# Six slots for expert tile loads, three for second-layer weights: how far ahead a load queue runs in a mixture-of-experts stage

## The chip, the cores and the metric

The kernel runs on one core of one Trainium2 chip. The metric is device time in microseconds (us) for one execution; lower is better. Engines are named as in the profile: PE (TensorE) for matmuls, DVE (VectorE), ACT (ScalarE), POOL (GpSimd) and SP (SyncE), which here does nothing but issue DMAs and wait.

## What is computed

An audio model's three parts on 128 sequences of 750 x 32 samples: patches of 16 samples at stride 8 become S = 92 tokens of D = 128 values (T = 128 x 92 = 11776 tokens); one attention layer with 8 heads; and a mixture of 8 experts, two per token, which is the part that the change touches. All of it is fp32. Cut to this part, with h1 the tokens after attention:

```python
t = layernorm(h1)                               # (11776, 128)
gates = softmax(t @ Wr + br)
top_vals, top_idx = top_k(gates, 2)
top_vals = top_vals / top_vals.sum(-1)
for e in range(8):
    h = relu(t @ W1[e] + b1[e])                 # 128 -> 512
    y = h @ W2[e] + b2[e]                       # 512 -> 128
    out = out + combine[:, e:e + 1] * y         # weight of expert e for this token, mostly 0
return h1 + out
```

## The kernel before

**Stages.** The first computes tokens and attention, the second adds the attention output, normalises, picks the two experts and scatters each token's row (128 values, the row number of its result, its weight) into `sorted_dram`, where rows of one expert lie together. The third is the expert stage, the fourth adds the two results of each token to `h1`. Each engine has a program of its own; they meet through semaphores.

**The expert stage** works on `TILES` = 53 tiles of `TT` = 512 rows, each of one expert. In which rows a tile begins and which expert it has is in two small tables (`wherei`, `whosei`) in SBUF, computed at run time; SP reads them with `value_load`. fp32 products are made of three matmuls of fp32r halves (`three`, L304: high x high, high x low, low x high), so a 128 x 512 x 128 product is three matmuls of 512 columns. Per tile:

- SP loads the rows into `tin` (260 KB), both halves of the first-layer weights into `w1t` (2 x 256 KB), the bias column into `b2t`, and the second-layer weights into `w2t` (512 KB). The weights come from SBUF, where all experts' halves lie.
- PE turns the rows (`turn_tile`, L1498, four transposes); ACT and DVE make the high and low half (`x_h`, `x_l`).
- PE does four parts of the first layer (`first_layer`, f = 0 to 3), ACT and DVE apply relu and split each (`hid_h` L900, `hid_l` L1205), and PE does four parts of the second layer (`second_layer`), which add up in one PSUM bank.
- ACT adds the bias (`yT`, L905), PE turns the result back (`turn_y`, L1523), DVE multiplies with the row's weight (`ytok`, L1214), and POOL scatters it with four indirect DMAs (L690) to `y_dram`. The rows' goals are read from the tile's own slot of `tin`, so that a slot is free only when its scatter has landed (semaphores `y_out`).

**Order on PE.** The work is laid out by hand over two tiles. Step n is: first layer of tile n part 0; second layer of n-1 part 2; first 1; second of n-1 part 3; first 2; turn of tile n+1; second of n part 0; first 3; turn back of n-1; second of n part 1.

**Order on SP.** One queue, in which each instruction waits for its turn. `load_tile(n, i, q)` (L470) waits until the scatter of the tile that last used the slot has landed. `load_w2` (L463) waits on `part_done`, the count of second-layer parts; `load_w1` (L453) on `hid_done`, the count of first-layer parts. Before the stage SP loads both weights of tiles 0 and 1, then tiles 0 and 1. Step n of SP is `load_tile(n + 2)`, `load_w2(n + 1)`, `load_w1(n + 2)`. `tin` has `XRING` = 4 slots, `w1t` and `w2t` two each.

**Loops.** `tiles` (L346) writes out the first `XRING` tiles, loops with a body of `XRING` tiles (11 rounds), and writes out the last six.

Of the kernel before, what the change touches and what calls it, by code (L numbers as in the profile page):

```python
# [7 lines left out]
F32 = mybir.dt.float32  # L8
F32R = mybir.dt.float32r
# [3 lines left out]
P = 128  # L13
# [3 lines left out]
D = 128  # L17
H, E = 8, 64
NE, FF = 8, 512
FC = FF // P  # L20
# [28 lines left out]
TR = TT // P  # L49
ROOM = T + TT  # L50
TILES = 2 * T // TT + NE - 1
# [4 lines left out]
Y_ROWS = 2 * T + (NE + SPARE) * TT  # L56
FIN = 4
MOST = T // TT
XRING = 4
WB = FC * 2 * D  # L60
SETUP = 11
assert 2 * T % TT == 0 and T % CT == 0 and GT <= 512 and HH * S == GT and H * S * D == S * H * D
# [2 lines left out]
def at_least(eng, sem, value):  # L65

    if isinstance(value, int) and value <= 0:
        return
    eng.wait_ge(sem, value)
# [14 lines left out]
def build(nc, x, tok_w, tok_b, wq, wk, wv, wlt, wr, br, w1, b1, w2, b2, out):  # L84
# [8 lines left out]
    with ExitStack() as ctx, nc.allow_non_contiguous_dma("biases once"):  # L93
        def sb(name, shape, dt=F32, stack=ctx):
            return stack.enter_context(nc.sbuf_tensor(name, shape, dt))

        def sem(name):
            return ctx.enter_context(nc.semaphore(name))
# [14 lines left out]
        w2s = sb("w2s", [P, NE, WB], F32R)  # L113
# [104 lines left out]
        third = ExitStack()  # L218
        tin = sb("tin", [P, XRING, TR, ROWW], stack=third)
        w1t = sb("w1t", [D, 2, 2, FF], F32R, stack=third)  # L220
        w2t = sb("w2t", [P, 2, WB], F32R, stack=third)
        b2t = sb("b2t", [D, XRING], stack=third)
        x_h = sb("x_h", [D, 2, TT], F32R, stack=third)
        x_l = sb("x_l", [D, 2, TT], F32R, stack=third)
# [57 lines left out]
        table, pads_in, spares_in = (sem(n) for n in ("table", "pads_in", "spares_in"))  # L282

        tile_in = [sem(f"tile_in{i}") for i in range(XRING)]
        w1_in, w2_in = ([sem(f"{n}{i}") for i in (0, 1)] for n in ("w1_in", "w2_in"))
        xt_done, xh_kept, xl_kept = (sem(n) for n in ("xt_done", "xh_kept", "xl_kept"))
        hid_done, hidh_kept, hidl_kept, part_done = (sem(n) for n in ("hid_done", "hidh_kept", "hidl_kept", "part_done"))
        yT_kept, yt_done, ytok_kept = (sem(n) for n in ("yT_kept", "yt_done", "ytok_kept"))
        y_out = [sem("y_out0"), sem("y_out1")]
# [14 lines left out]
        def three(dst, wh, wl, vh, vl, start, stop):  # L304

            mm(dst, wh, vh, start=start, stop=False)  # L306
            mm(dst, wh, vl, start=False, stop=False)  # L307
            return mm(dst, wl, vh, start=False, stop=stop)  # L308
# [37 lines left out]
        def tiles(eng, step):  # L346

            for n in range(XRING):
                step(n, 0, n)
            with eng.Fori(1, (TILES - 2) // XRING) as i:  # L350
                for q in range(XRING):
                    step(XRING * i + q, i, q)
# [33 lines left out]
        def _(sp):  # L386
# [66 lines left out]
            def load_w1(n, q):  # L453

                e = sp.value_load(whosei[0:1, bass.ds(n, 1)], min_val=0, max_val=NE - 1)
                at_least(sp, hid_done, FC * (n - 1))
                for half, src in ((0, w1_h), (1, w1_l)):
                    sp.dma_start(w1t[:, q % 2, half].bitcast(F32),
                                 src[:, bass.ds(e * FF, FF)].bitcast(F32)).then_inc(w1_in[q % 2], 16)
                at_least(sp, yT_kept, n - XRING + 1)  # L460
                sp.dma_start(b2t[:, q % XRING:q % XRING + 1], b2T[:, bass.ds(e, 1)]).then_inc(w1_in[q % 2], 16)

            def load_w2(n, q):  # L463

                e = sp.value_load(whosei[0:1, bass.ds(n, 1)], min_val=0, max_val=NE - 1)
                at_least(sp, part_done, FC * (n - 1))
                sp.dma_start(w2t[:, q % 2].bitcast(F32), w2s[:].rearrange("p e n -> p (e n)")[:, bass.ds(e * WB, WB)].bitcast(F32)
                             ).then_inc(w2_in[q % 2], 16)

            def load_tile(n, i, q):  # L470

                row = sp.value_load(wherei[0:1, bass.ds(n, 1)], min_val=0, max_val=SORTED_ROWS - TT)
                at_least(sp, y_out[q % 2], 16 * TR * (2 * i + q // 2 - 1))
                sp.dma_start(tin[:, q], sorted_dram[bass.ds(row, TT), :].rearrange("(p r) w -> p r w", p=P)
                             ).then_inc(tile_in[q], 16)

# [6 lines left out]
            for n in (0, 1):  # L483
                load_w1(n, n)
                load_w2(n, n)
            sp.wait_ge(pads_in, 16 * NE)
            sp.wait_ge(spares_in, 16 * SPARE)
            for half in (0, 1):
                sp.wait_ge(scattered[half], 16 * 2 * RT * ((NCH + 1 - half) // 2))
            load_tile(0, 0, 0)  # L490
            load_tile(1, 0, 1)

            def tile(n, i, q):
                if not isinstance(n, int) or n + 2 < TILES:
                    load_tile(n + 2, i + (q + 2) // XRING, (q + 2) % XRING)
                if not isinstance(n, int) or 2 <= n + 1 < TILES:
                    load_w2(n + 1, q + 1)
                if not isinstance(n, int) or n + 2 < TILES:
                    load_w1(n + 2, q + 2)

            tiles(sp, tile)
            for half in (0, 1):
                sp.wait_ge(y_out[half], 16 * TR * ((TILES + 1 - half) // 2))
# [739 lines left out]
        def _(pe):  # L1243
# [257 lines left out]
            def first_layer(n, i, q, f):  # L1501
                b = q % 2
                if f == 0:
                    at_least(pe, xl_kept, n + 1)
                    at_least(pe, w1_in[b], 48 * (2 * i + q // 2 + 1))
                at_least(pe, hidl_kept, FC * (n - 1) + f + 1)
                high, low = (w1t[:, b, half, f * P:(f + 1) * P] for half in (0, 1))
                three(hid_ps[f][:], high, low, x_h[:, b], x_l[:, b], True, True).then_inc(hid_done, 1)

            def second_layer(n, i, q, f):  # L1510
                b = q % 2
                if f == 0:
                    at_least(pe, yT_kept, n - 1)
                    at_least(pe, w2_in[b], 16 * (2 * i + q // 2 + 1))
                at_least(pe, hidl_kept, FC * n + f + 1)
                high, low = (w2t[:, b, (2 * f + half) * D:(2 * f + half + 1) * D] for half in (0, 1))
                three(y_ps[b][:], high, low, hid_h[:, f], hid_l[:, f], f == 0, f == FC - 1).then_inc(part_done, 1)

            def turn_y(m, b):
# [8 lines left out]
            def tile(n, i, q):  # L1528
                now, past_i, past_q = is_tile(n), i if q else i - 1, (q - 1) % XRING
                if now:  # L1530
                    first_layer(n, i, q, 0)
                if is_tile(n - 1):
                    second_layer(n - 1, past_i, past_q, 2)
                if now:
                    first_layer(n, i, q, 1)
                if is_tile(n - 1):
                    second_layer(n - 1, past_i, past_q, 3)
                if now:
                    first_layer(n, i, q, 2)
                if is_tile(n + 1):  # L1540
                    turn_tile(n + 1, i, q + 1)
                if now:
                    second_layer(n, i, q, 0)
                    first_layer(n, i, q, 3)
                if is_tile(n - 1):
                    turn_y(n - 1, past_q % 2)
                if now:
                    second_layer(n, i, q, 1)
# [24 lines left out]
```

## Time and profile before

| what | value |
|---|---|
| median of 3 runs | 1882.02 us (1876.79 to 1886.24) |
| the profiled execution | 1880.06 us |
| its span in the trace | 1878.3 us |
| PE busy over the span | 1603.6 us, 85% |
| DVE, ACT, POOL busy | 1173.8, 1033.5, 766.2 us |
| instructions | 34091 |

The trace is of one execution. Its time in a view counts from the span's start. A row of the timeline gives start, duration, engine, line, operation, output and input; in brackets the idle time of the engine before it and what ended that. PEld is the load of weights into PE, beside the matmuls. Matmuls overlap in PE's pipeline, so the distance between starts says more than the duration. DMA issues stand under the engine that issues them (SPq). The chain is followed back from the last instruction to whatever released it each time.

### The profile page before, as it was taken

The page shows a single profiled execution, that of the slowest core. Times are in us where ns is not written, and L with a number is a line of the kernel's source. Part 1 is how long each engine was busy: PE and PEld are TensorE (multiplying, and loading weights), DVE is VectorE, ACT ScalarE, POOL GpSimd, SP SyncE. Part 2 cuts the span into 40 slices and gives each one's busy share as a digit, 9 for nine tenths or more (in the row PEclk, how much of TensorE's full clock was granted, in tenths as well). Part 3 has the DMA queues.
Part 4 walks back from the last instruction along what each step waited for, and adds up shares of the span by engine and source line. Part 5 has one row for each costly group of instructions (what it writes and reads, how often), then busy time and mean ns, then how long its engine had stood idle before and what let it go on. Part 6 is the DMA issues. An engine that isn't in the chain of part 4 may idle for free.

```text
span 1878.3 us, 34091 instructions
## 1 busy us (share of the span) xinstructions
PE 1603.6 (85%) x8684; PEld 1281.7 (68%) x8684; DVE 1173.8 (62%) x2860; ACT 1033.5 (55%) x2207; POOL 766.2 (41%) x884
## 2 busy tenths in 40 slices
PE   6689999999999999999877887887848888888840
PEld 4567888887888878887666666676636666667630
DVE  3568888888888888888465554545525455555532
ACT  2467777877778777777443433333314444444420
POOL 1443333333233333333474444344434445545455
PEclk8899999999999999999898888878859999999985
DMA  2312222222222222223733433443245566556658
GB/s 75 116 45 89 78 83 78 70 88 87 74 80 74 84 88 72 82 81 122 266 135 129 168 132 129 148 149 129 79 141 188 189 205 213 199 201 214 204 176 305
DMA packets 126439, 247.32 MB, mean 132 GB/s; under 512 B 23856, under 2 KB 75200, under 8 KB 123456
## 3 DMA queue, kind: packets, MB, share of 16 engines
q1 hardware_dynamic: 103952, 204.37, 31.0%
q0 software_dynamic: 15008, 34.34, 5.6%
q10 hardware_dynamic: 7440, 8.15, 1.2%
q8 instruction: 17, 0.28, 0.1%
q14 instruction: 22, 0.18, 0.0%
HBM read 100.78 MB, written 90.43 MB: 102 GB/s over the span
## 4 chain that ended last, share of the span: by engine, by line
PE 50%; issue 18%; DVE 8%; DMA 7%; POOL 7%; another core or an unknown queue 3%; ACT 3%; SPq 2%; DVEq 0%; POOLq 0%; ACTq 0%
PE bank L306 10%; PE bank L308 8%; PE bank L307 8%; PE bank L1330 5%; PE bank L1260 4%; PE bank L1358 3%; PE bank L1392 3%; DMA w2t<-w2s 3%; POOL y_scratch L690 2%; DMA y_scratch<-ytok,tin 2%; PE bank L1407 2%; POOL rstdA L563 1%; PE bank L1251 1%; DVE total L1005 1%
## 5 line engine op out<-in xcount | busy, mean ns | idle before, releaser
L556 POOL TENSOR_TENSOR prob<-expo,inv 92x368 f32<-92x368 f32 x256 | 204.8, 800 | 518.8 <-DVE inv L1015 518.8
L690 POOL DMA_INDIRECT y_scratch<-ytok,tin x212 | 202.9, 957 | 227.5 <-DVE ytok L1214 152.9
L1205 DVE SCALAR_TENSOR_TENSOR hid_l<-bank,hid_h 128x512 fp32r<-128x512 f32 x212 | 146.3, 691 | 186.4 <-ACT hid_h L900 118.7
L838 ACT ACTIVATE aT_h<-bank 128x512 fp32r<-128x512 f32 x184 | 109.4, 599 | 239.8 <-PE bank L1392 154.8
L900 ACT ACTIVATE hid_h<-bank 128x512 fp32r<-128x512 f32 x212 | 126.3, 598 | 203.1 <-PE bank L308 157.0
L1058 DVE TENSOR_TENSOR aT_l<-bank,aT_h 128x512 fp32r<-128x512 f32 x184 | 126.5, 691 | 150.0 <-ACT aT_h L838 96.1
L663 POOL DMA_INDIRECT sorted_scratch<-trow,posi x184 | 179.8, 977 | 55.8 <-issue 55.8
L1330 PE MATMUL bank<-z,xnT 128*92 128x368 f32 x512 | 201.6, 475 | 0.0
L1039 DVE TENSOR_TENSOR w2s<-bank,w2s 128x368 fp32r<-128x368 f32 x256 | 136.8, 535 | 69.2 <-ACT w2s L793 69.1
L1010 DVE TENSOR_REDUCE peak<-bank 92x4 f32<-92x368 f32 x256 | 136.1, 532 | 68.5 <-PE bank L1330 65.7
L784 ACT ACTIVATE expo<-cent 92x368 f32<-92x368 f32 x256 | 129.9, 508 | 73.8 <-DVE cent L1020 65.8
L1028 DVE TENSOR_TENSOR probT_l<-bank,probT_h 92x368 fp32r<-92x368 f32 x256 | 135.0, 527 | 22.6 <-ACT probT_h L770 22.6
L749 ACT ACTIVATE z<-bank 128x368 f32<-128x368 f32 x256 | 122.0, 477 | 34.5 <-PE bank L308 32.1
L306 PE MATMUL bank<-aT_h,wlt_h 128*128 128x512 f32 x184 | 92.7, 504 | 55.5 <-issue 28.5
L1020 DVE TENSOR_TENSOR cent<-bank,peak 92x368 f32<-92x368 f32 x256 | 137.4, 537 | 1.1
L1005 DVE TENSOR_REDUCE total<-expo 92x4 f32<-92x368 f32 x256 | 133.8, 523 | 5.9 <-ACT expo L784 5.9
L1392 PE MATMUL bank<-ident,arow 128*128 128x128 f32 x736 | 134.1, 315 | 2.5 <-DMA hch<-h_scratch 1.9
L1392 PEld LDWEIGHTS bank<-ident,arow 128*128 128x128 f32 x736 | 105.9, 162 | 42.1 <-issue 16.4
L793 ACT ACTIVATE w2s<-bank 128x368 fp32r<-128x368 f32 x256 | 121.5, 475 | 18.1 <-PE bank L308 15.2
L815 ACT ACTIVATE val<-bank 128x368 f32<-128x368 f32 x256 | 119.7, 468 | 20.9 <-PE bank L308 20.8
L1358 PE MATMUL bank<-ident,prob 92*92 92x92 f32 x1024 | 124.3, 244 | 6.1 <-POOL prob L556 6.1
L306 PE MATMUL bank<-hid_h,w2t 128*128 128x512 f32 x212 | 93.8, 442 | 38.4 <-DMA w2t<-w2s 30.0
(190 smaller groups left out, 4093.8 us busy)
## 6 DMA issues: line engine op xcount, KB each, us to landing
ax_scratch<-val SPq DMA_DIRECT2D x64, 736.0 KB, 3.5
arow<-ax_scratch SPq DMA_DIRECT2D x23, 2048.0 KB
w2t<-w2s SPq DMA_DIRECT2D x53, 512.0 KB
tin<-sorted_scratch SPq DMA_DIRECT2D x53, 260.0 KB
w1t<-w_h SPq DMA_DIRECT2D x53, 256.0 KB
w1t<-w_l SPq DMA_DIRECT2D x53, 256.0 KB
xin<-in_x_dram SPq DMA_DIRECT2D x32, 372.0 KB
yin<-y_scratch SPq DMA_DIRECT2D x46, 256.0 KB, 4.6
```

The source lines that it names most:

```text
L306: mm(dst, wh, vh, start=start, stop=False)
L307: mm(dst, wh, vl, start=False, stop=False)
L308: return mm(dst, wl, vh, start=False, stop=stop)
L556: nc.gpsimd.tensor_tensor(prob[:, k % 2], expo[:, k % 2], inv[:, k % 2].unsqueeze(2).to_broadcast([S, HH, S]), ALU.mult).then_inc(prob_kep ...
L663: pool.indirect_dma_start(out=sorted_dram, out_offset=bass.IndirectOffsetOnAxis(ap=posi[:, q, choice, r:r + 1], axis=0), in_=trow[:, q, ch ...
L690: pool.indirect_dma_start(out=y_dram, out_offset=bass.IndirectOffsetOnAxis(ap=tin[:, b, r, D:D + 1].bitcast(I32), axis=0), in_=ytok[:, b % ...
L1005: V.tensor_reduce(total[:, ks % 2], expo[:, ks % 2], AX_X, ALU.add).then_inc(total_kept, 1)
L1020: V.tensor_tensor(cent[:, k % 2], sc, peak[:, k % 2].unsqueeze(2).to_broadcast([S, HH, S]), ALU.subtract).then_inc(cent_kept, 1)
L1205: V.scalar_tensor_tensor(hid_l[:, f], hid_ps[f][:], 0.0, hid_h[:, f].bitcast(F32), ALU.max, ALU.subtract).then_inc(hidl_kept, 1)
L1330: mm(score_ps[k % 2][0:S, 0:GT], xnT[:, q, b * S:(b + 1) * S], z[:, q, b, half * HH:(half + 1) * HH, :], start=True, stop=True).then_inc(s ...
L1358: ins = nc.tensor.transpose(probT_ps[kt % 2][0:S, m * S:(m + 1) * S], prob[:, kt % 2, m], ident[0:S, 0:S])
L1392: ins = nc.tensor.transpose(turn_ps[j % TURNS][:, r * P:(r + 1) * P], arow[q][:, r, j * P:(j + 1) * P], ident[:])
```

## The change

`XRING` goes from 4 to 6, so `tin`, `b2t` and the semaphores `tile_in` have six slots and the loop has a body of six tiles (7 rounds, after six tiles written out). `w2t` and its semaphores get three slots. Tile loads are issued for tile n+3 instead of n+2, second-layer weights for n+2 instead of n+1, and they stand ahead of the tile load in SP's step. One more load of each stands before the stage. Waits change with the sizes. `w1t` stays at two slots, two tiles ahead.

```diff
-XRING = 4
+XRING = 6
+WRING = 3
...
-        w2t = sb("w2t", [P, 2, WB], F32R, stack=third)
+        w2t = sb("w2t", [P, WRING, WB], F32R, stack=third)
...
-        w1_in, w2_in = ([sem(f"{n}{i}") for i in (0, 1)] for n in ("w1_in", "w2_in"))
+        w1_in = [sem("w1_in0"), sem("w1_in1")]
+        w2_in = [sem(f"w2_in{i}") for i in range(WRING)]
...
             def load_w2(n, q):
 
                 e = sp.value_load(whosei[0:1, bass.ds(n, 1)], min_val=0, max_val=NE - 1)
-                at_least(sp, part_done, FC * (n - 1))
-                sp.dma_start(w2t[:, q % 2].bitcast(F32), w2s[:].rearrange("p e n -> p (e n)")[:, bass.ds(e * WB, WB)].bitcast(F32)
-                             ).then_inc(w2_in[q % 2], 16)
+                at_least(sp, part_done, FC * (n - WRING + 1))
+                sp.dma_start(w2t[:, q % WRING].bitcast(F32), w2s[:].rearrange("p e n -> p (e n)")[:, bass.ds(e * WB, WB)].bitcast(F32)
+                             ).then_inc(w2_in[q % WRING], 16)
 
             def load_tile(n, i, q):
 
                 row = sp.value_load(wherei[0:1, bass.ds(n, 1)], min_val=0, max_val=SORTED_ROWS - TT)
-                at_least(sp, y_out[q % 2], 16 * TR * (2 * i + q // 2 - 1))
+                at_least(sp, y_out[q % 2], 16 * TR * (XRING // 2 * (i - 1) + q // 2 + 1))
...
             for n in (0, 1):
                 load_w1(n, n)
                 load_w2(n, n)
+            load_w2(2, 2)
...
             load_tile(0, 0, 0)
             load_tile(1, 0, 1)
+            load_tile(2, 0, 2)
 
             def tile(n, i, q):
-                if not isinstance(n, int) or n + 2 < TILES:
-                    load_tile(n + 2, i + (q + 2) // XRING, (q + 2) % XRING)
-                if not isinstance(n, int) or 2 <= n + 1 < TILES:
-                    load_w2(n + 1, q + 1)
+                if not isinstance(n, int) or 3 <= n + 2 < TILES:
+                    load_w2(n + 2, q + 2)
+                if not isinstance(n, int) or n + 3 < TILES:
+                    load_tile(n + 3, i + (q + 3) // XRING, (q + 3) % XRING)
                 if not isinstance(n, int) or n + 2 < TILES:
                     load_w1(n + 2, q + 2)
...
-                    at_least(pe, w1_in[b], 48 * (2 * i + q // 2 + 1))
+                    at_least(pe, w1_in[b], 48 * (XRING // 2 * i + q // 2 + 1))
...
-                    at_least(pe, w2_in[b], 16 * (2 * i + q // 2 + 1))
+                    at_least(pe, w2_in[q % WRING], 16 * (XRING // WRING * i + q // WRING + 1))
```

## Rows read from the trace of the kernel before

**Rows 1.** Timeline of PE, first transpose of tiles 1, 2, 3 and 52

```profile
1402.76 0.41 PE L1498 MATMUL bank<-ident,tin 128*128 128x128 f32 x1
...
1409.37 0.27 PE L1498 MATMUL bank<-ident,tin 128*128 128x128 f32 x1
...
1415.83 0.27 PE L1498 MATMUL bank<-ident,tin 128*128 128x128 f32 x1
...
1794.96 0.33 PE L1498 MATMUL bank<-ident,tin 128*128 128x128 f32 x1 [0.32 <-DMA tin<-sorted_scratch]
```

**Rows 2.** Stretches: window, us; PE, PEld, DVE, ACT, POOL busy; PEclk, DMA share, GB/s

```profile
1402.76:1794.96 392.20, 347.68 (x1630) 270.19 (x1628) 203.07 (x306) 183.58 (x307) 188.56 (x197) 0.99 0.59 200
200.00:800.00 600.00, 593.30 (x3516) 484.59 (x3515) 492.28 (x1201) 471.34 (x1087) 191.06 (x231) 1.00 0.23 80
```

**Rows 3.** Chain that ended last, in a steady tile: start, us, what

```profile
1596.27 0.96 POOL y_scratch L690
...
1597.53 2.23 DMA y_scratch<-ytok,tin
1599.94 0.35 SPq L474
...
1600.99 2.82 DMA w2t<-w2s
```

**Rows 4.** Waits of PE, 1402 to 1795 us: total us, times, longest

```profile
PE bank L306 <- DMA w2t<-w2s: 30.0, 34, 1.3
PE bank L1498 <- DMA tin<-sorted_scratch: 6.2, 9, 1.6
...
PE bank L306 <- DVE hid_l L1205: 3.6, 6, 1.0
```

**Rows 5.** Waits of SP, the same stretch

```profile
SPq L474 <- DMA y_scratch<-ytok,tin: 84.4, 44, 6.0
```

**Rows 6.** Timeline of all engines but PEld, 1606.8 to 1610.1 us

```profile
1606.86 0.40 PE L306 MATMUL bank<-x_h,w1t 128*128 128x512 f32 x1
1607.09 0.40 PE L307 MATMUL bank<-x_l,w1t 128*128 128x512 f32 x1
1607.30 0.69 DVE L1214 TENSOR_TENSOR ytok<-bank,tin 128x512 f32<-128x512 f32 x1
...
1608.80 0.95 POOL L690 DMA_INDIRECT y_scratch<-ytok,tin  x1 [2.72 <-DVE ytok L1214]
...
1610.06 0.96 POOL L690 DMA_INDIRECT y_scratch<-ytok,tin  x1 [0.31 <-issue]
```

**Rows 7.** Timeline of SP's DMA issues, a steady tile and a busy one

```profile
1599.94 0.35 SPq L474 DMA_DIRECT2D tin<-sorted_scratch  x1
1600.99 0.51 SPq L467 DMA_DIRECT2D w2t<-w2s  x1
1602.26 0.48 SPq L458 DMA_DIRECT2D w1t<-w_h  x1
...
1603.53 0.54 SPq L461 DMA_DIRECT2D b2t<-b2T  x1
...
1663.78 0.35 SPq L474 DMA_DIRECT2D tin<-sorted_scratch  x1
...
1670.65 0.34 SPq L474 DMA_DIRECT2D tin<-sorted_scratch  x1
```

**Rows 8.** Chain that ended last, after the turn of tile 52

```profile
1795.61 0.89 issue
...
1799.27 0.90 issue
```

**Rows 9.** DMA view, 200 to 840 us, then the instruction row of 1470 to 1785 us

```profile
DMA packets 38688, 51.01 MB, mean 80 GB/s; under 512 B 1259, under 2 KB 38688, under 8 KB 38688
...
q1 hardware_dynamic: 38688, 51.01, 22.9%
...
q14 instruction: 1, 0.01, 0.0%
```

More of the change, by code:

```diff
@@ L1513, in second_layer @@
                     at_least(pe, yT_kept, n - 1)
-                    at_least(pe, w2_in[b], 16 * (2 * i + q // 2 + 1))
+                    at_least(pe, w2_in[q % WRING], 16 * (XRING // WRING * i + q // WRING + 1))
                 at_least(pe, hidl_kept, FC * n + f + 1)
-                high, low = (w2t[:, b, (2 * f + half) * D:(2 * f + half + 1) * D] for half in (0, 1))
+                high, low = (w2t[:, q % WRING, (2 * f + half) * D:(2 * f + half + 1) * D] for half in (0, 1))
                 three(y_ps[b][:], high, low, hid_h[:, f], hid_l[:, f], f == 0, f == FC - 1).then_inc(part_done, 1)
```

## The prediction

> **What bounds the kernel now.** I read the stages first. The expert stage runs from the turn of tile 1 at 1402.76 us to the turn of tile 52 at 1794.96 us [rows 1]: 392.2 us for 51 tiles, **7.69 us a tile**. Over this stretch PE is busy for 347.7 of 392.2 us at a granted clock of 0.99, DVE for 203, ACT for 184 and POOL for 189 [rows 2]. No engine is full, so something is waited for; the first stage shows what full looks like, 593.3 us of 600 [rows 2].
>
> What a tile costs when nothing is waited for can be read at the start of the stage: the turns of tiles 1, 2 and 3 begin at 1402.76, 1409.37 and 1415.83 us [rows 1], so 6.61 and **6.46 us** apart. Both hold the full work of a tile (24 matmuls of 512 columns, eight transposes), and the second is the first one wholly without the slow matmuls of the stage's start. They run before any transfer of the result of an earlier tile is waited for.
>
> Then the chain of waits, for one steady tile [rows 3]: POOL issues the last of four scatters of a tile's result, it lands 2.23 us later, SP issues the tile load (L474), then issues the second-layer weights, those take 2.82 us to arrive, and PE starts the second layer. This repeats through the whole stage. The waits agree: PE waited for `w2t` 34 times, 30.0 us in total, and for `tin` 6.2 us [rows 4]; weight loads that stood just before show more of the same idle time. On SP the wait that recurs is L474, the tile load, for the scatter: 84.4 us in 44 tiles [rows 5]. The weight load isn't late because its buffer is late. It is late because it is queued on SP behind a tile load whose slot isn't free: with four slots and loads two ahead, the load of tile n+2 waits until tile n-2 is scattered, and the weights of n+1 stand behind it.
>
> **The change, part by part.**
>
> *Tile loads.* In step n SP now loads tile n+3 into a ring of six, so it waits for the scatter of n-3, not n-2: one whole step more. What a scatter needs after `ytok` is kept: 0.81 us to the first issue, 1.26 us from issue to issue [rows 6], so 3.78 us to the fourth, and 2.23 us to land [rows 3]: 6.82 us. `ytok` of n-3 is kept early in step n-1: 1607.98 us against the step's first matmul at 1606.86, 1.1 us in [rows 6]. At 6.46 us a step it has landed 1.1 + 6.8 - 6.5 = 1.4 us into step n. SP comes to this load only behind the second-layer wait below, which ends some 2.8 us into the step (four blocks of three matmuls, 0.70 us each by the 0.23 us from matmul to matmul [rows 6]), and behind that load's issue. So the wait of L474 goes to nothing, with over 2 us in hand. Before, the scatter of n-2 landed 1.4 us into step n+1, with two issues and a landing of 2.82 us to come before PE's second layer, five blocks and a turn (some 4 us) into that step: that is the stall. A tile load now has to land for the turn in step n+2, so a late one has two steps.
>
> *Second-layer weights.* Loads of n+2 instead of n+1, three buffers, and ahead of the tile load in SP's queue. The wait is for the second layer of n-1, as before in absolute terms. Behind this wait stand the tile load and the first-layer weights of n+2. The first needs to arrive two steps later; the second waits itself for the first layer of tile n, at the end of the step, so nothing is held. The weights have a step and a half for their 2.82 us. The 30.0 us of PE's wait go, and the 6.2 us with them.
>
> *What is late next.* SP itself. Its stretch per tile without the wait is (392.2 - 84.4) / 51 = **6.04 us** [rows 1, 5]. Its order inside a tile is seen in [rows 7]: tile load, second-layer weights 1.05 us later, first-layer weights 1.27 us after that, `b2t` another 1.27 us later. The change adds nothing to a tile: same five transfers, same three reads of a table. 6.04 is under 6.46, by only 0.4 us. SP's worst tiles, 1663.78 to 1670.65, took 6.87 us nearly without a wait [rows 7]. But after the change SP is ahead of PE by a step, so a slow tile is made good in the next ones. POOL needs 0.81 + 4 x 1.26 = 5.85 us a tile with the idle time behind the last issue [rows 6], also under 6.46. ACT and DVE have 184/51 = 3.6 and 203/51 = 4.0 us. The DMA engines' share of 0.59 at 7.69 us [rows 2] is 0.70 at 6.46, short of full. DMAs in flight beside each other may slow one another; their landings are not on the path by then.
>
> *Residue.* PE also waited 3.6 us for `hid_l` [rows 4], 0.07 us a tile. I keep that, as nothing in the change touches it: 6.53 us a tile. Bounds: 6.46 below, and above SP's 6.87 in every tile. I take 6.53 because 6.46 is what PE does and SP's mean, not its worst, sets what it can deliver. 51 x (7.69 - 6.53) = 59.2 us gained.
>
> *Start.* A third load of second-layer weights now stands on SP ahead of the first tile load, and the chain there runs through SP's issues. One such load takes 1.27 us of SP [rows 7]. Nothing covers it: PE idles. It also puts 512 KB more in front of the tile. Bounds: 1.27 and 1.27 + 2.82 (if the tile's transfer had to queue behind the whole of it) [rows 3]. I take 1.3, nearest to the issue, since now too a 512 KB load stands immediately before. The third tile load comes after the first two and delays nobody.
>
> *End.* Tile 52's second-layer weights are late now: the chain has stalls of 0.89 and 0.90 us between the last turn and the last scatter [rows 8]. They go: 1.8 us. The rest of the tail (POOL's last eight scatters, the last stage) is untouched.
>
> *Unrolling.* Seven rounds of six replace eleven of four, each engine's loop overhead falls by four rounds, and code grows. Cost taken as nothing: see the fourth rival.
>
> **Sum.** Profiled execution 1880.06 us (span 1878.3 and 1.8 us around it). -59.2 + 1.3 - 1.8 = -59.7, so 1820.4. The median of the runs, 1882.02, is 2.0 us above the profiled one: **1822 us**.
>
> **Rivals.**
>
> 1. *SP becomes the bound.* For it: only 0.4 us of room, table reads and issues that take longer in some tiles, and its worst tile at 6.87 us. Against it: the mean of 6.04 includes those tiles. If all took 6.87: 51 x 0.82 = 41.8 gained, less 1.3, plus 1.8: 1882.0 - 42.3 = **1840**.
>
> 2. *Half the wait comes back in another place.* The scatters, three weight transfers and the tile load now overlap at will, and a landing that is twice as long, or a chain through `ytok`'s two buffers, stops PE again. For it: the share of 0.70. Against it: every such landing has a step or more of slack. A period half-way, 7.1 us: 51 x 0.59 = 30.1, with -0.5 for the ends: **1851**.
>
> 3. *It doesn't do what it says*: the part_done wait, now first in SP's step, holds the other loads as the scatter did. Then the period stays at 7.69 and the ends add 1.3: **1883**, no change. Against it: that wait ends 2.8 us into a step by PE's own order, and what stands behind it isn't due before the step after next.
>
> 4. *Slower: the code of a round no longer stays in the engines' instruction memory.* PE issues 32 matmuls and 32 weight loads a tile (1630 in 51 tiles [rows 2]), so 256 a round now and 384 then, waits not counted. If each turn back fetched code, seven rounds would pay for it; it decides for slower when a round loses over 59.7/7 = 8.5 us. At 10 us: 1822 + 70 = **1892**. Against it: from 1470 to 1785 us, ten rounds, there is one instruction packet [rows 9]; and from 200 to 840 us, where a round of the first-stage loop (two of 32 groups, in some 850 us, so 53 us) holds 3516 x 53/600 = 311 matmuls and as many loads, every one of 38688 packets is on q1, the data queue: none fetches code [rows 2, 9]. A round of over 600 instructions stays resident on PE.
> The Trainium skill, Runtime: NRT & Kernel Launch, section Instruction fetch mechanics, gives 2048 instructions to PE and 512 to the other engines in blocks of 256, and says that a taken branch outside the current window "forces a DMA fetch of the target page before execution can continue". By that rule PE's round fits and the rival falls; the trace agrees for PE. For the others the rule leaves a doubt if a round spans three blocks, which no row here settles.
>
> **How the numbers follow.** Forecast 0.77, rival 1 0.10, rival 2 0.07, rival 3 0.03, rival 4 0.03. A measurement of this kernel tells some 0.5% (9.4 us) from no change: faster 0.94, same 0.03, slower 0.03. Range: below, 6.46 us a tile and no cost at the start give 1882.0 - 62.7 - 1.8 = 1817.5, and the runs differ by 5 us from their median, so 1812. Above, it takes in rivals 1 and 2: 1853. Outside lie rivals 3 and 4 and the tails, under 0.15.
>
> **What would show it.** Right: turns of tiles 6.5 us apart; PE's wait for `w2t` near zero; L474's wait for the scatter near zero, SP waiting instead for PE (L467 and L458); PE busy for over 0.97 of the stage; the first turn 1.3 us later. Wrong: SP never waiting in steady state (rival 1); PE waiting for `w1t`, `tin` or `w2t` (rival 2); L467's wait as long as L474's was and PE's `w2t` wait unchanged (rival 3); instruction packets once a round (rival 4). A granted clock that falls in this stage would break the sum too; it stood at 0.99.

## The result, and the profile after

The changed kernel takes **1898.05 us** (median of 11 runs, 1888.5 to 1902.28) against 1882.54 for the kernel before in the same comparison: a ratio of 1.0069 [1.0047, 1.0091]. It is slower by 0.7%, where 1822 us was predicted. Its profiled execution took 1903.87 us.

What the prediction said about the wait did come true. On SP the tile load (now L476) no longer waits for a scatter at all. The waits of PE and of SP in the expert stage, 1402 to 1840 us, in the kernel after (line, releaser, total us, times, longest):

```profile
PE bank L1527 <- ACT yT L909: 21.4, 9, 4.3
PE bank L308 <- DVE hid_l L1209: 12.6, 7, 6.7
PE bank L308 <- DVE x_l L1205: 12.6, 6, 3.8
PE bank L308 <- issue: 10.9, 6, 3.7
```

```profile
SPq L469 <- PE bank L310: 23.5, 13, 4.0
...
SPq L469 <- remote: 20.7, 7, 4.4
```

Against [rows 4, 5]: the 30.0 us of `w2t`, the 6.2 us of `tin` and the 84.4 us of L474 are gone. SP now waits for PE. But PE has four waits of 57.5 us in sum that were small or absent before (`hid_l` had 3.6 us), and all are for ACT, DVE or nothing that the profile shows. They are few and long: up to 6.7 us, where those of before were at most 1.6 us.

The turns of tiles show where they lie. Timeline of PE in the kernel after, first transposes of a tile:

```profile
1404.92 0.73 PE L1502 MATMUL bank<-ident,tin 128*128 128x128 f32 x4
...
1541.16 0.60 PE L1502 MATMUL bank<-ident,tin 128*128 128x128 f32 x4
1547.62 0.60 PE L1502 MATMUL bank<-ident,tin 128*128 128x128 f32 x4
1554.08 0.60 PE L1502 MATMUL bank<-ident,tin 128*128 128x128 f32 x4
1560.71 0.60 PE L1502 MATMUL bank<-ident,tin 128*128 128x128 f32 x4
1574.28 0.60 PE L1502 MATMUL bank<-ident,tin 128*128 128x128 f32 x4
1580.73 0.60 PE L1502 MATMUL bank<-ident,tin 128*128 128x128 f32 x4
...
1817.47 0.60 PE L1502 MATMUL bank<-ident,tin 128*128 128x128 f32 x4
```

Tiles of 6.46 us stand beside one of 13.57 us (1560.71 to 1574.28). In the stage there are 13 such tiles, of 10.1 to 15.3 us, two to five apart; together they are 80.1 us over 6.46 each. From tile 1 to tile 52 it is 412.55 us, **8.09 us a tile** where [rows 1] had 7.69: the 62.7 us that 51 tiles of 6.46 us would have given came, and 83.1 us were lost on top.

Here is the inside of one stall. Timeline of all engines in the kernel after:

```profile
1557.68 0.39 PE L310 MATMUL bank<-x_h,w1t 128*128 128x512 f32 x1
...
1559.08 0.39 PE L310 MATMUL bank<-x_h,w1t 128*128 128x512 f32 x1
...
1559.82 0.60 ACT L904 ACTIVATE hid_h<-bank 128x512 fp32r<-128x512 f32 x1 [2.95 <-issue]
...
1560.48 0.40 PE L310 MATMUL bank<-x_h,w1t 128*128 128x512 f32 x1
...
1561.01 0.96 POOL L694 DMA_INDIRECT y_scratch<-ytok,tin  x1 [0.30 <-issue]
...
1562.28 0.95 POOL L694 DMA_INDIRECT y_scratch<-ytok,tin  x1 [0.30 <-issue]
1562.46 0.40 PE L310 MATMUL bank<-x_h,w1t 128*128 128x512 f32 x1
1562.63 0.01 SPq L460 DMA_DIRECT2D w1t<-w_h  x1
1563.42 0.00 SPq L460 DMA_DIRECT2D w1t<-w_l  x1
1563.54 0.96 POOL L694 DMA_INDIRECT y_scratch<-ytok,tin  x1 [0.30 <-issue]
1565.63 0.00 SPq L463 DMA_DIRECT2D b2t<-b2T  x1
1565.69 0.60 ACT L904 ACTIVATE hid_h<-bank 128x512 fp32r<-128x512 f32 x1 [5.27 <-remote]
...
1567.20 1.11 PE L1527 MATMUL bank<-ident,yT 128*128 128x128 f32 x4 [4.35 <-ACT yT L909]
...
1568.54 0.63 PE L309 MATMUL bank<-hid_l,w2t 128*128 128x512 f32 x1
1568.96 0.63 PE L310 MATMUL bank<-hid_h,w2t 128*128 128x512 f32 x1
1569.39 0.63 PE L308 MATMUL bank<-x_h,w1t 128*128 128x512 f32 x1
```

The four rows of PE's L310 with `w1t` end the four first-layer groups of one tile. ACT's evictions of them (`hid_h`) wait for nothing but PE. In the kernel before, such an eviction begins 0.43 us (the median of 212) after its group's last matmul has started. Here the first begins 2.1 us after (1557.68 to 1559.82) and the second **6.6 us** after (1559.08 to 1565.69); the third and fourth follow behind it, 6.6 and 5.5 us late. The trace's records of the semaphores say the same: PE's count of first-layer groups rises at 1565.67, 1566.49 and 1566.65 us, while PE has ended no group since 1562.86. PE runs out of operands behind its matmul of 1562.46 and stands for 4.35 us, for a `yT` that ACT makes only behind the late evictions. SP is slow at the same time and without a wait in the records: from the second half of `w1t` to `b2t` takes it 2.21 us. In a tile without a stall the same step takes 0.62 us, by SP's issues:

```profile
1585.56 0.02 SPq L460 DMA_DIRECT2D w1t<-w_h  x1
1585.62 0.48 SPq L460 DMA_DIRECT2D w1t<-w_l  x1
1586.24 0.51 SPq L463 DMA_DIRECT2D b2t<-b2T  x1
```

So no engine is busy with the missing work, and PE waits for no transfer; PE's signals come late. What runs all the while is POOL. Its scatters (L694), in the kernel after:

```profile
1554.70 0.96 POOL L694 DMA_INDIRECT y_scratch<-ytok,tin  x1 [2.75 <-DVE ytok L1218]
...
1558.49 0.96 POOL L694 DMA_INDIRECT y_scratch<-ytok,tin  x1 [0.30 <-DVE ytok L1218]
1559.75 0.96 POOL L694 DMA_INDIRECT y_scratch<-ytok,tin  x1 [0.30 <-issue]
```

Eight follow one another 1.26 us apart, from 1554.70 to 1563.54: the next tile's `ytok` was there before the last tile's scatters were through, so the pause between two tiles' scatters is 0.30 us. The late signal gets through at 1565.69, 1.2 us after the last of the eight has ended.

Each of the 13 long tiles begins 0.5 to 1.7 us after the first scatter behind a short pause, and every short pause up to the last long tile has such a tile behind it. The pause was 0.30 us in eight of the 13 cases and 0.56 to 1.2 us in the other five; everywhere else up to there it was at least 2.5 us. In the kernel before it was 2.6 to 3.1 us (POOL's timeline in four steady tiles, 1570 to 1597 us, which the scatters of [rows 3] end).

Late signals stand in the trace of before as well, but few and shorter: there 3 of 212 evictions begin more than 2 us after their group's last matmul, here 53. All three begin 1.0 to 1.2 us after the last of a tile's four scatters has ended. This is one of them, in the kernel before (PE's and ACT's rows are 2.60 us apart):

```profile
1652.26 0.40 PE L308 MATMUL bank<-x_h,w1t 128*128 128x512 f32 x1
...
1652.66 0.96 POOL L690 DMA_INDIRECT y_scratch<-ytok,tin  x1 [0.30 <-issue]
...
1654.86 1.67 ACT L900 ACTIVATE hid_h<-bank 128x512 fp32r<-128x512 f32 x3 [2.84 <-PE bank L308]
```

The clock followed. In the stall above the matmuls behind the gap are 0.42 us apart, not 0.23: the lower of TensorE's two levels, 1.2 GHz (the granted clock is 0.50 from 1567 to 1572 us), after 4.35 us in which PE did nothing. Stretches of the kernel after (columns as in [rows 2]), then of the kernel before:

```profile
1402.00:1824.00 422.00, 365.19 (x1655) 289.71 (x1654) 203.09 (x311) 179.94 (x311) 191.47 (x200) 0.93 0.55 188
...
1650.00:1700.00 50.00, 39.47 (x177) 31.64 (x176) 22.02 (x34) 19.55 (x34) 23.15 (x25) 0.88 0.54 182
```

```profile
1650.00:1700.00 50.00, 43.86 (x208) 33.71 (x207) 25.84 (x39) 23.51 (x41) 25.73 (x27) 1.00 0.61 205
```

A mean of 0.93 of full speed over 422 us is 29.5 us of full speed missing, at most what the clock cost. Of PE's waits 54.0 us lie between the turns of tiles 1 and 52; the 29.1 us that then remain of the 83.1 fit that.

### The profile page after: what moved, and what is told of

Same layout as the page of the kernel before. It is cut to its first block, busy times and chain, and to the rows that moved or that the text cites. A ratio compares the mean times of both kernels' runs of the same rounds, so it can differ in the third digit from the quotient of the medians.

```text
span 1902.1 us, 34002 instructions
## 1 busy us (share of the span) xinstructions
PE 1615.7 (85%) x8684; PEld 1297.5 (68%) x8684; DVE 1171.4 (62%) x2860; ACT 1027.1 (54%) x2207; POOL 766.7 (40%) x884
## 4 chain that ended last, share of the span: by engine, by line
PE 61%; issue 15%; DVE 8%; POOL 5%; another core or an unknown queue 4%; ACT 3%; DMA 2%; SPq 1%; DVEq 0%; POOLq 0%; ACTq 0%
PE bank L308 13%; PE bank L310 12%; PE bank L309 11%; PE bank L1334 5%; PE bank L1264 4%; PE bank L1396 3%; PE bank L1362 3%; PE bank L1411 2%; POOL rstdA L567 1%; PE bank L1527 1%; PE bank L1502 1%; PE bank L1255 1%; DVE total L1009 1%; PE bank L1286 1%
## 5 line engine op out<-in xcount | busy, mean ns | idle before, releaser
L694 POOL DMA_INDIRECT y_scratch<-ytok,tin x212 | 202.9, 957 | 250.1 <-DVE ytok L1218 165.8
L774 ACT ACTIVATE probT_h<-bank 92x368 fp32r<-92x368 f32 x256 | 119.4, 466 | 0.3
```

Source lines behind the costliest of these rows:

```text
L694: pool.indirect_dma_start(out=y_dram, out_offset=bass.IndirectOffsetOnAxis(ap=tin[:, b, r, D:D + 1].bitcast(I32), axis=0), in_=ytok[:, b % ...
```

## The experiments

Twelve kernels, the first four on one chip, the next four on a second, the last four on a third. The chips differ (the kernel before takes 1877, 1887 and 1875 us on them), so compare by the ratios, which are to the kernel before on the same chip. In the expectations theory A is that POOL's scatters in a row delay the signals, with theories B (the layout and the longer loop) and C (the second-layer weights two tiles ahead and first in SP's queue) against it. Turns are read as above, from tile 1 to tile 52. The diffs are against the changed kernel unless said otherwise, cut at `...`. In the third, fifth, ninth and twelfth run the last stage also reads rows of another tensor of the same size, so that their output is not the reference's; that edit is not shown.

**Rings and loop alone.** Six and three slots and the loop of six, but loads two and one ahead in the old order.

```diff
...
-                if not isinstance(n, int) or 3 <= n + 2 < TILES:
-                    load_w2(n + 2, q + 2)
-                if not isinstance(n, int) or n + 3 < TILES:
-                    load_tile(n + 3, i + (q + 3) // XRING, (q + 3) % XRING)
+                if not isinstance(n, int) or n + 2 < TILES:
+                    load_tile(n + 2, i + (q + 2) // XRING, (q + 2) % XRING)
+                if not isinstance(n, int) or 2 <= n + 1 < TILES:
+                    load_w2(n + 1, q + 1)
```

> The changed kernel with its six and three slots and its loop of six tiles, but tile loads issued two ahead, second-layer weights one ahead, and in the order of before. Theory A (scatters of one tile that follow the last ones without a pause hold up the signals of PE and the work of SP for some 5 us): the scatter wait on SP's queue comes back, no scatter group follows another without a pause, about 1882 us as before. Theory B (the layout, the longer loop or the additional slots themselves do it): stalls of 4 to 7 us every fourth or fifth tile stay, 1895 us or more.

Measured: 1878.36 us, ratio 0.9997 [0.9966, 1.0028], with the waits of before: 25.7 us for `w2t` in PE's, 79.4 us for the scatter in SP's (1402 to 1740 us). Theory B is out: the layout and the unrolling cost nothing that can be measured here, and the third and fifth run have the same layout and loop at full pace without a stall.

**Tile loads alone three ahead.** Second-layer weights one ahead in two slots; they still stand before the tile load.

```diff
-WRING = 3
+WRING = 2
...
-                    load_w2(n + 2, q + 2)
+                    load_w2(n + 1, q + 1)
```

> The changed kernel with tile loads three ahead, but second-layer weights only one ahead in two slots. Theory A: the queue is free of the scatter wait all the same, tiles run at 6.46 us until scatters bunch, so the stalls of 4 to 7 us come as in the changed kernel, 1890 to 1905 us. Theory C (the second-layer weights two ahead put too much on the queues at once, and that is what holds up PE and SP): no stalls, 6.5 to 6.7 us a tile, 1820 to 1835 us.

Measured: 1880.46 us, 1.0018 [0.9988, 1.0048]. The same picture of 6.46 us tiles and 13 of over 9 us (up to 13.5), 7.96 us a tile. PE has no wait for `w2t` or `tin`. Tile loads three ahead bring the stalls by themselves; theory C is not needed for them. The total is some 10 us less than theory A was given.

**No scatters.** POOL only signals in their place.

```diff
-                        pool.indirect_dma_start(
-                            out=y_dram, ...).then_inc(y_out[b % 2], 16)
+                        nc.gpsimd.sem_inc(y_out[b % 2], 16)
```

> The changed kernel without the scatters of the expert stage: POOL only signals in their place, and the last stage reads other rows of the same size, so the output isn't the reference's. Theory A: no stall at all, turns 6.46 us apart through the whole stage, 1815 to 1825 us. Theories B and C: the scatters aren't the cause, stalls of 4 to 7 us stay, 1885 us or more.

Measured: 1802.62 us, 0.9605 [0.9543, 0.9666]; every tile from the second on takes 6.46 to 6.48 us, no exception. That is the predicted stage, so the rest of the change can carry its period. The total is 12 us under the range that was given; it also holds a shorter end (70.5 us from the turn of tile 52 to the end, against 83.3 in the kernel before).

**A pause between two tiles' scatters.** Before a tile's scatters POOL also waits for the second first-layer group of the tile two later (in POOL's step n it scatters tile n-1).

```diff
+                    if not isinstance(n, int) or n + 1 < TILES:
+                        pool_waits((hid_done, FC * (n + 1) + 2))
```

> The changed kernel in which POOL starts the scatters of a tile only when PE has done the second part of the first layer of the tile two later, some 1 us after they could start, so that POOL can't catch up and bunch them. Theory A in its strict form (only scatters without a pause between two tiles do harm): stalls gone or rare, 6.5 to 6.8 us a tile, 1820 to 1840 us. Theories B and C: nothing changes, 1890 to 1905 us. If the scatters do harm by their number per time and not by a missing pause, stalls stay too, with pauses between the groups.

Measured: **1835.44 us** (1818.98 to 1839.85), 0.9765 [0.9683, 0.9847]; 6.81 us a tile, one of over 9 us. POOL's timeline and the stage in this kernel:

```profile
1560.18 0.96 POOL L696 DMA_INDIRECT y_scratch<-ytok,tin  x1 [0.30 <-issue]
1561.44 0.96 POOL L696 DMA_INDIRECT y_scratch<-ytok,tin  x1 [0.30 <-issue]
1564.33 0.96 POOL L696 DMA_INDIRECT y_scratch<-ytok,tin  x1 [1.92 <-PE bank L310]
```

```profile
1395.92:1749.83 353.91, 342.83 (x1642) 272.07 (x1643) 200.58 (x308) 172.52 (x309) 188.62 (x197) 0.99 0.66 225
```

The same four scatters a tile, the same 0.96 us each, but 1.92 us of rest between two tiles' (the median is 1.95) instead of none: the long stalls go, and the clock stays at 0.99. Late signals don't go altogether: 19 evictions still begin over 2 us after their group. A wait was added and the kernel became 1.5 to 3.2% faster than the kernel before.

**Plain stores.** The same bytes from POOL's queue, to fixed rows.

```diff
-                        pool.indirect_dma_start(
-                            out=y_dram, ...).then_inc(y_out[b % 2], 16)
+                        at = (b * TR + r) * P
+                        pool.dma_start(y_dram[at:at + P, :], ytok[:, b % 2, r]).then_inc(y_out[b % 2], 16)
```

> The changed kernel with each indirect scatter replaced by a plain store of the same 128 rows by POOL's queue to fixed rows; the last stage reads other rows of the same size, so the output isn't the reference's. If any DMA that POOL issues does the harm (its software queue), stalls of 4 to 7 us stay, 1880 us or more. If only the indirect form does it, 1803 to 1815 us as without scatters.

Measured: 1811.31 us, 0.961 [0.9583, 0.9636]. Costliest groups of POOL, then a stretch of 298 us, in this kernel:

```profile
L695 POOL DMA_DIRECT2D y_scratch<-ytok x191 | 102.0, 541 | 230.7 <-DVE ytok L1217 205.0 <-issue 25.8
```

```profile
1402.00:1700.00 298.00, 298.00 (x1469) 243.49 (x1468) 182.12 (x276) 164.21 (x276) 94.44 (x177) 1.00 0.70 239
```

PE is busy for all 298 us, every tile is 6.46 us, and more is moved than before (239 GB/s against 200 in [rows 2]). So it is not the traffic. One of these takes 541 ns of POOL, an indirect one 957 to 960, so POOL rests long between two tiles' stores:

```profile
1505.60 1.60 POOL L695 DMA_DIRECT2D y_scratch<-ytok  x3 [4.32 <-DVE ytok L1217]
```

No run has plain stores in longer rows or without a rest between rows. Whether the kind, the longer hold on POOL or the missing rest matters, this run doesn't tell.

**Even gaps.** Scatter r of a tile waits for first-layer group r+1 of the tile two later.

```diff
+                        if not isinstance(n, int) or n + 1 < TILES:
+                            pool_waits((hid_done, FC * (n + 1) + r + 1))
```

> The changed kernel in which each of the four scatters of a tile waits for one part of the first layer of the tile two later, so that they start 1.4 to 1.9 us apart instead of 1.26, spread over the whole step. If what does harm is many scatters in a row, this is at least as good as a pause between the tiles: 1815 to 1835 us. If a scatter does harm only where no pause of a microsecond or so stands between two tiles (a queue that has to drain), the spread ones, which leave no such pause, come out slower than 1835 us, near the changed kernel's 1898.

Measured: 1845.74 us, 0.9792 [0.9763, 0.9821]; 7.01 us a tile, none over 9, between the two ranges that were given. But the even gaps did not come about: in 30 of 49 tiles (tiles 1 to 49) all four scatters still start under 1.3 us apart, and the median pause before them is 1.92 us. The run is mostly the fourth over again, and it doesn't tell what even gaps would do.

**Rows of eight.** The scatters of every second tile are held until the next tile's `ytok` is kept.

```diff
-                               (ytok_kept, m + 1))
+                               (ytok_kept, m + 2 if (q - 1) % 2 == 0 and (not isinstance(m, int) or m + 1 < TILES) else m + 1))
```

> The changed kernel in which POOL holds the scatters of every even tile until the result of the next is there, so that eight scatters come in a row every second tile. Theory A: a stall in every pair of tiles instead of every fourth or fifth tile, 26 stalls instead of 13, 1930 to 1990 us. If bunching isn't the cause, it stays at 1898 us.

Measured: 1962.63 us, 1.040 [1.0366, 1.0434], in the range that was given. POOL's timeline in this kernel:

```profile
1570.22 0.96 POOL L694 DMA_INDIRECT y_scratch<-ytok,tin  x1 [9.21 <-DVE ytok L1218]
...
1579.07 0.96 POOL L694 DMA_INDIRECT y_scratch<-ytok,tin  x1 [0.30 <-issue]
```

9.13 us a tile, 23 tiles of over 9 us (26 were expected; 13 in the changed kernel), and 85 evictions that begin over 2 us after their group (53 there); 9.21 us of rest ahead of a row don't help. The edit also holds results back: from 1402 to 1740 us DVE waits 4.6 us that the profile puts down to the landing of scatters, which is far from the size of the loss. With the pause of the fourth run this is the theory in both directions: the same scatters, only set otherwise in time, give ratios of 0.9765, 1.0069 and 1.040.

**Even gaps in the kernel before.** The edit of the sixth run, put on the kernel before.

> The kernel before, with scatters spread as in e6_even. Four slots and loads two ahead make the last scatter of a tile a part of the chain, and it comes later by some 1.5 us: theory A, with the stalls of before being none, expects slower than before, 1885 to 1960 us. If the irregular tiles of before (8.4 to 9.5 us) come from bunched scatters too, these go, but the period still rises.

Measured: 2003.48 us, 1.0619 [1.0591, 1.0647], above the range that was given. Waits of PE and of SP there, 1402 to 1740 us:

```profile
PE bank L306 <- DMA w2t<-w2s: 38.0, 30, 1.5
PE bank L1500 <- DMA tin<-sorted_scratch: 34.2, 23, 3.3
```

```profile
SPq L474 <- DMA y_scratch<-ytok,tin: 140.2, 30, 6.7
```

With four slots a later last scatter is on the path of [rows 3] itself: 10.12 us a tile. The hold even closes it to a ring, as the last scatter waits for a group that PE does behind the second-layer weights of its step. No eviction here begins over 2 us after its group. The hold only pays with the slack that the change brings; the two belong together.

**Two indirect and two plain in each tile.** Scatters 0 and 1 stay, stores 2 and 3 go as in the plain run, to rows of their own.

```diff
...
+                        if r < 2:
+                            pool.indirect_dma_start(out=y_dram, ...).then_inc(y_out[b % 2], 16)
+                        else:
+                            at = SPARE_Y + (b * TR + r) * P
+                            pool.dma_start(y_dram[at:at + P, :], ytok[:, b % 2, r]).then_inc(y_out[b % 2], 16)
```

> The changed kernel with two of a tile's four scatters indirect, the other two plain stores to spare rows; the last stage reads other rows of the same size, so the output isn't the reference's. If indirect DMAs issued in a row do the harm, two with two plain ones behind them do none or little: 1808 to 1820 us. If the harm grows with their number alone, half of the 95 us between the changed kernel and the one without scatters stays: 1840 to 1860 us.

Measured: 1812.42 us, 0.966 [0.9616, 0.9705], 6.46 us a tile. Two indirect ones with plain ones after them cost no more than four plain ones (0.961): the harm isn't proportional to their number. The whole row is shorter too, and POOL rests longer than in the run with a pause:

```profile
1501.09 1.00 POOL L696 DMA_INDIRECT y_scratch<-ytok,tin  x1 [3.04 <-DVE ytok L1223]
```

Whether two instead of four or the rest of 3 us does it stays open.

**Second-layer weights one ahead, with the pause.** The second run's kernel with the fourth's edit.

> Tile loads three ahead, second-layer weights one ahead in two slots, and the pause before each tile's scatters of e4_spaced. If the freed scatter wait is all that the change gives, as the even tiles of e2_tiles3 say, this equals e4_spaced: a ratio to before of 0.970 to 0.982. If the third weight slot is needed to ride over the small stalls, it is slower by 10 us or more.

Measured: 1834.4 us (1826.49 to 1838.45), 0.979 [0.9743, 0.9836]; 6.82 us a tile, as with all of the change. The freed tile load is the whole gain; the third slot for weights and their being two ahead add nothing that shows. Their place ahead of the tile load in SP's queue is kept here and was not tested alone.

**Pairs.** Scatters 0 and 2 of a tile wait for the first-layer groups 1 and 3 of the tile two later.

```diff
+                        if r % 2 == 0 and (not isinstance(n, int) or n + 1 < TILES):
+                            pool_waits((hid_done, FC * (n + 1) + r + 1))
```

> The changed kernel with the scatters held in two pairs by PE's progress, so that never more than two come in a row. If the length of a row of scatters sets the harm, better than e4_spaced with its rows of four: a ratio to before under 0.972. If a pause of a certain length is needed to recover, about as e6_even and e4_spaced, 0.975 to 0.982.

Measured: 1838.23 us, 0.9806 [0.9761, 0.985]; 7.03 us a tile and three of over 9. Here too the hold mostly failed to part the scatters: in 40 of 49 tiles the second pair starts under 1.3 us after the first, with a median pause of 2.0 us before the four. So this run doesn't test rows of two either.

**Fixed row numbers.** The indirect stores stay, but their row numbers are constants that name neighbouring rows.

```diff
+        fixed = sb("fixed", [P, 2, TR], I32)
...
-                            out=y_dram, out_offset=bass.IndirectOffsetOnAxis(ap=tin[:, b, r, D:D + 1].bitcast(I32), axis=0),
+                            out=y_dram, out_offset=bass.IndirectOffsetOnAxis(ap=fixed[:, b % 2, r:r + 1], axis=0),
```

> The changed kernel with indirect scatters whose row numbers are constants, 128 neighbouring rows each, the same rows that a plain store would write; the last stage reads other rows of the same size, so the output isn't the reference's. If the indirect operation on POOL itself holds up the others, stalls stay as in the changed kernel, 1885 to 1905 us. If it is the writes to rows that lie apart in memory, 1805 to 1820 us as with plain stores.

Measured: 1883.57 us, 1.0049 [1.0024, 1.0074], 1.4 us under the range that was given for stalls. POOL's group in this kernel, 1402 to 1720 us:

```profile
L695 POOL DMA_INDIRECT y_scratch<-ytok,fixed x160 | 153.2, 958 | 183.1 <-DVE ytok L1220 131.1 <-issue 52.1
```

The stalls remain (11 tiles of over 9 us, up to 13.7). So neither the scattered rows in memory nor the reads of the numbers out of `tin` do it. What is left is POOL's work on the stores themselves: rows of them, 958 ns each, with too little rest.

Together, by what stands in POOL's queue per tile. The pause is POOL's idle time before a tile's first store (median of tiles 1 to 49); late evictions are those of `hid_h`, of 212, that begin more than 2 us after their group's last matmul has started:

| POOL's stores | ratio | time, us | us a tile | pause, us | late evictions |
|---|---|---|---|---|---|
| none | 0.9605 | 1803 | 6.46 | - | 0 |
| four plain | 0.961 | 1811 | 6.46 | 4.3 | 0 |
| two indirect, two plain | 0.966 | 1812 | 6.46 | 3.0 | 0 |
| four indirect, pause after four | 0.9765 | 1835 | 6.81 | 2.0 | 19 |
| four indirect, the kernel before | 1 | 1883 | 7.69 | 2.8 | 3 |
| four indirect, unheld (the change) | 1.0069 | 1898 | 8.09 | 3.8, but 0.3 to 1.2 in 14 tiles | 53 |
| four indirect, in rows of eight | 1.040 | 1963 | 9.13 | 0.3 in every second tile | 85 |

The three runs without a late eviction are those with fewer or no indirect stores, and in two of them POOL also has its shortest rows and longest rests: the kind of store and the rest change together.

## Why the prediction was wrong

*Tile loads*: right. L476 has no wait for a scatter. *Second-layer weights*: right in that PE's waits for `w2t` and `tin` are gone; but in the second run, with the tile loads alone, PE has no wait for them either. *Clean tile of 6.46 us*: right, it is the commonest tile of the kernel after. *Unrolling at nothing*: right, by the first run; the fourth rival's instruction fetches don't appear either. DMA view of the kernel after, whole span, queues that carry code:

```profile
q8 instruction: 18, 0.29, 0.1%
q14 instruction: 24, 0.20, 0.0%
```

The first run, with the same loop of six and the kernel before's pace, has the same 18 and 24, so the stalls don't come from them. By that rule (the Trainium skill, Runtime: NRT & Kernel Launch, section Instruction fetch mechanics) PE's round fits in the instruction memory; the trace agrees, and the doubt that was left for the other engines is settled by the run.

***What is late next* is the step that failed.** It concluded that nothing else would be late, so 6.53 us a tile and 59.2 us gained; measured were 8.09 us a tile and 20.3 us lost, because PE's signals came late beside POOL's scatters. It listed SP with 6.04 us a tile and POOL with 5.85, "also under 6.46", and stopped there: each queue was asked only whether it can keep up. POOL can, and still does: 191.5 us of scatters in 422 us. But four scatters are 3 x 1.26 + 0.96 = 4.74 us [rows 6]; at 7.69 us a tile that leaves a rest of 2.95 us between two tiles', at 6.46 us one of 1.7, and 1.1 us of it (0.81 behind `ytok`, 0.30 behind the last) is not slack. A `ytok` that varies by 0.6 us from tile to tile makes the slack nothing. The wait of L474 that the change removes had been keeping a tile's scatters apart. What a row of them without a pause does to the others was not asked. The trace of before had a sign of it: the three evictions that began 2.2 to 2.6 us after their group, each behind a row of four scatters. (It also has a row of seven, from 1635.03 us, beside a tile of 9.44 us, but there PE's long wait is one of 1.6 us for `tin`, and the evictions are at most 1.0 us behind their groups.) Means hid it as well: POOL's idle time for `ytok` is 152.9 us in 392 us before and 165.8 us in 422 us after, hardly another share; only the single pauses differ.

*Residue*: `hid_l` was kept at 0.07 us a tile, "as nothing in the change touches it". It became 12.6 us of the stage, with `x_l` and `yT` beside it. Of the 3.6 us of before, 0.2 and 0.3 us stand right behind two of the late evictions (1510 to 1520 and 1650 to 1660 us): the term was kept by its size, and its cause was not asked.

*Start*: 1.3 us predicted, tile 1 turns 2.2 us later; tile 0's turn alone differs by up to 10 us among the experiments (1390.0 to 1400.2 us), so this term can't be read. *End*: -1.8 us predicted, +1.3 measured (84.6 us from the turn of tile 52 to the end, against 83.3): PE waits twice for `yT` there, 1.19 and 0.78 us, the second as in the kernel before, and 1.5 us for `x_l`. The two stalls of [rows 8] were also misread: the first stands before a second-layer matmul of tile 51, the second before the first-layer matmul with which tile 52 begins (`x_h,w1t`, 1800.17 us), so neither is a wait for tile 52's second-layer weights. The sum of the three: 20.3 + 2.2 + 1.3 = 23.8 us, the difference of the two spans.

*Rivals*: rival 1 (SP) is out, SP waits for PE. Rival 2 had the right form, a wait that comes back elsewhere, and named the path through `ytok`; it priced it at half of the wait and put the cause in landings. Its real price is more than the whole gain. Rival 3 gives nearly the measured time by the wrong way: the wait was removed. Only rival 4 was slower, and it fell. The case that happened had no place in the chances, and 0.03 for slower was too little for a change after which a queue is 90% full (5.85 of 6.46 us). The last condition, that a fall of the granted clock would break the sum, came true: 0.93 against 0.99.

**What stays open.** The runs show that indirect DMAs in a row on POOL go with late signals from PE and slow instructions on SP, and that a pause removes the long stalls. They don't show what is shared between them, nor whether plain stores would do the same in a longer row, without a rest or at 957 ns each. Nor does any run have all four indirect stores of a tile in rows of one or two at the full pace: the two that were meant to did not get them. The version with a pause keeps 0.35 us a tile over 6.46; its 19 late evictions are the likely cause, which no run tests.

## What to carry to other kernels

When a change removes the wait that paces a loop, list for every queue not only its work per tile against the new period but the pause that is left between its bursts, and look in the old trace for single signals that come late beside such a burst. If a queue of indirect DMAs loses its pause, give it back with an explicit wait for something that PE does in each tile: here that turned a loss of 0.7% into a gain of 2.3% (1.5 to 3.2%). And read the single tiles, not their mean: two kernels of nearly equal time, this one and the one before, had tiles of mostly 7.2 to 8.5 us in the one case and a mix of 6.46 and 10 to 15 in the other.

## What the runs showed of the hardware

An indirect store of 128 rows takes POOL 957 ns, a plain one 541 ns. Beside indirect ones in a row, 1.26 us apart, ACT got PE's signals late: up to 2.6 us after a group's last matmul began in the kernel before, 6.6 us in the stall shown, where 0.43 us is usual. That one got through 1.2 us after the row had ended, and SP took 2.21 us for a step of 0.62 us meanwhile. With four plain stores a tile and a rest of 4.3 us, or two indirect and two plain ones and a rest of 3.0 us, no eviction began over 2 us after its group. After a gap of 4.35 us TensorE ran at 1.2 GHz (granted clock 0.50): matmuls 0.42 us apart and not 0.23. The Trainium skill, DMA: Bandwidth & Descriptors, section SWDGE vs HWDGE vs iDMA, says that for DMAs issued from GpSimd, direct and indirect alike, one of its cores computes the descriptors in software. The runs agree that both kinds hold POOL (541 and 957 ns); by that alone plain stores might disturb the others too, and no run here has them in longer rows or without a rest between rows.
